# Two-choice expert rows: one result row per choice and token, and the engine of some low halves

### Which function is being tuned?

```python
xn = layernorm(x)
# linear attention, 32 heads of 64
q, k, v = relu(xn @ Wq), relu(xn @ Wk), xn @ Wv
kv = einsum('hsd,hse->hde', k, v)
a  = (q @ kv) / clip(q @ k.sum(seq), 1e-6) @ Wo + bo
# block 2: causal softmax attention (16 heads of 16) and a mixture of 8 experts, 2 per token
y  = xn + softmax_attention(rmsnorm(xn) * w_ln1) @ Wo2.T
m  = rmsnorm(y) * w_ln2
top_logits, top_idx = top_k(m @ Wr.T, 2); probs = softmax(top_logits)
moe = sum over the 2 choices: probs * (Wd[e] @ (silu(Wg[e] @ m) * (Wu[e] @ m)))
return x + a + (y + moe)
```

### What was edited?

The expert rows are no longer added in DRAM. A new DRAM tensor y_places has one row per choice and token (2 x 512), a region for rows of padding behind them, and each block's rows are scattered to it without addition and without waiting for the block before. out is no longer stored early: base becomes an addition of VectorE to the accumulator, and at the end both choices are read back and added (four back and four mix steps rather than two). Padding rows, which went to a shared region behind out, now each have a row of their own. The low halves of the linear attention's weights in chunks 0, 5, 6 and 7 move from GpSimd to VectorE. SCHEDULE is a new order of the steps.

```diff
+BACK_AFTER = NB - 3
+LOW_ON_DVE = (0, 5, 6, 7)
 SCHEDULE = """
-    ln0 ln1 xs xs xs xs xn ra ra xn xn xn wf x2T x2T W ra ra ra wf W xT xT qf W wf ra kf xb W part qf v part part vf
...
-    ws dn hT jT ws G U ws ws dn hT put q G kh put dn U o ws put oT put hT o o o W dn put back oT oT mix y back mix y
-    fin fin
+    ra ln0 ln1 xs xs xs ra xs xn xn ra ra xn xn wf x2T x2T W wf W xT xT qf kf ra ra W part kf part W qf v wf W part k
...
+    G ws xj q dn put U kh q ws hT jT G ew o o put U put ws ws dn hT put ws o G U o hT dn put dn put back back oT oT y
+    back mix back y mix mix fin mix fin
 """
 def takes_part(e, s):
...
+    if s[0] == "W":
+        return e in ("act", "dve" if s[1] in LOW_ON_DVE else "pool")
...
+        back = [xn2, raw_e[SLOT[BACK_AFTER]][:, 0:NT * D].rearrange("p (t d) -> p t d", t=NT)]
...
+        put = [sem(f"put{n}") for n in range(YR)]
...
-                    sp.dma_start(out[S:S + P], zeros[:]).then_inc(zeroed, 16)
-                elif kind == "base":
-                    w.on("dve", ("yf", 1))
-                    sp.dma_start(rows(out[0:S]), sof[:]).then_inc(base_stored, 16)
...
-                        sp.wait_ge(base_stored, 16)
+                        w.on("dve", ("base", 1))
...
                 elif kind == "back":
-                    n = s[1]
-                    sp.wait_ge(put, 16 * len(PUTS))
-                    w.on("pe", ("jT", NB - 1))
-                    sp.dma_start(back[:, 2 * n:2 * n + 2, :], rows(out[0:S])[:, 2 * n:2 * n + 2]).then_inc(back_in[n], 16)
+                    _, n, half = s
+                    for parity in range(YR):
+                        sp.wait_ge(put[parity], 16 * len(range(parity, NB, YR)))
+                    if n:
+                        w.on("dve", ("ws", BACK_AFTER, 2))
+                    else:
+                        w.on("pe", ("jT", NB - 1))
+                    sp.dma_start(back[n][:, 2 * half:2 * half + 2, :],
+                                 rows(y_places[n * S:(n + 1) * S])[:, 2 * half:2 * half + 2]).then_inc(back_in[n][half], 16)
...
-            def put_after(s):
-                n = PUTS.index(s)
-                if n:
-                    pool.wait_ge(put, 16 * n)
-                else:
-                    pool.wait_ge(base_stored, 16)
...
                     w.on("act", ("dn", j))
-                    put_after(s)
-                    pool.indirect_dma_start(out=out, out_offset=bass.IndirectOffsetOnAxis(ap=number_of[:, j:j + 1], axis=0),
-                                            in_=yb[:, j % YR], in_offset=None, compute_op=ALU.add).then_inc(put, 16)
+                    pool.indirect_dma_start(out=y_places, out_offset=bass.IndirectOffsetOnAxis(ap=number_of[:, j:j + 1], axis=0),
+                                            in_=yb[:, j % YR], in_offset=None).then_inc(put[j % YR], 16)
...
                 elif kind == "dn":
                     if j >= YR:
-                        act.wait_ge(put, 16 * (PUTS.index(("put", j - YR)) + 1))
+                        act.wait_ge(put[j % YR], 16 * (j // YR))
...
+                elif kind == "W":
+                    _, c, j = s
+                    last = rest(chunk_weight(1, c, j).rearrange("p c n -> p (c n)"), raw_a[:, j, :],
+                                chunk_weight(0, c, j).rearrange("p c n -> p (c n)"))
...
+                elif kind == "base":
+                    at = slice(2 * s[1], 2 * s[1] + 2)
+                    w.on("dve", ("yf", s[1]))
+                    add_free(s)
+                    last = nc.vector.tensor_tensor(acc[:, at, :], sof[:, at, :], acc[:, at, :], ALU.add)
...
                 elif kind == "places":
+                    nc.vector.tensor_scalar(place_of_y[:], share_of[:], -float(S), float(S), ALU.mult, ALU.add)
...
-                    nc.vector.tensor_copy(number_of[:], numbers)
+                    nc.vector.tensor_tensor(number_of[:], place_of_y[:], numbers, ALU.add)
...
-    out = nc.dram_tensor("out", [S + P, D], F32, kind="ExternalOutput").ap()
+    out = nc.dram_tensor("out", [S, D], F32, kind="ExternalOutput").ap()
+    y_places = nc.dram_tensor("y_places", [(TOP + 1) * S + NB * P, D], F32, kind="Internal").ap()
```

More of the change, by code:

```diff
@@ new lines @@
+    part k W v q vf ra W q kv part kv k part stack part kh vf v part part part v stack o S wf part o o o E q S k part
+    oT oT stack stack E q S T T E kv kv ra S ra kh T ra T AV E T o S W T AV E o T T AV S W W T E o AV T S T o AV ra E
+    T S W T T AV E v S T ra T E q AV S ew T E AV k S T T T E oT oT AV xb S ra T T AV E y ra S E y S T T E q AV S T T E
+    AV ra k S T T W ra AV E v T S W ra T AV T E kv T AV W S T ra T E AV kv S W W T E T k AV S T AV kh T E v S T W T E
+    v AV S AV E k S T T T E T o AV zero S E o T o T AV S E o kv S T T E kv AV S T T AV E T ra q S AV T W T E q T oT S
@@ new lines @@
+    ra kh AV oT T T E k AV T S ra AV E v T o W S o E ra T AV T o S T T E o AV T AV T foT ra AV v oT foT oT ws k yf yf
+    rms base y xm y base W mT mT W W ws q ra kv logits q kv rank top kh ew k v k scatter v scatter W o o o scatter
+    scatter ra o ra W kv scatter scatter ra W q scatter kv W q kh ws scatter xj oT k ra v ws W o k v oT xj o o xj o
+    tails kv jT kv jT oT kh ws G U ws ew jT ws G hT xj U places xj q ws ra dn hT ws ew ew G U ws jT xj ws dn ew oT hT
+    ws G xj U ws dn put ws ws xj jT ws hT y ra ws ra y W W G xj jT ew dn put put U ws W ew G jT U hT ws ra put jT ws q
@@ L89 @@
+    xj hT dn ws ew G U W ws dn xj put ws jT k hT ws k ws G put o o U ws ew jT dn ew W hT ws G U ew ws ws v v xj dn ws
+    hT jT G U ws jT xj o ws ew o hT dn ws ws kv xj G U ws dn oT oT ws G hT ws put U kv ew jT ws dn put hT put ws ws jT
+    G ws xj q dn put U kh q ws hT jT G ew o o put U put ws ws dn hT put ws o G U o hT dn put dn put back back oT oT y
+    back mix back y mix mix fin mix fin
 """
@@ L95, in order @@
     steps = {
-        **{s: [(s,)] for s in ("ln0", "ln1", "xb", "base", "zero", "rms", "xm", "logits", "top", "rank", "tails", "places")},
+        **{s: [(s,)] for s in ("ln0", "ln1", "xb", "zero", "rms", "xm", "logits", "top", "rank", "tails", "places")},
         **{s: [(s, t) for t in tiles] for s in ("xn", "xs", "wf")},
-        **{s: [(s, n) for n in range(2)] for s in ("xT", "x2T", "qf", "kf", "vf", "foT", "yf", "mT", "back", "mix", "fin")},
+        **{s: [(s, n) for n in range(2)] for s in ("xT", "x2T", "qf", "kf", "vf", "foT", "yf", "mT", "base", "fin")},
         "part": [("part", b, n, a) for b in range(2) for n, a in ((0, 0), (1, 0), (0, 1), (0, 2), (1, 1), (1, 2))],
@@ L105, in order @@
         "kh": [("kh", c) for c in chunks],
+        **{s: [(s, n, half) for half in range(2) for n in range(TOP)] for s in ("back", "mix")},
         "o": [("o", c, t) for c in chunks for t in tiles],
@@ L123 @@
 ENGINES = {
-    "ra": "sp", "part": "sp", "stack": "sp", "zero": "sp", "base": "sp", "tails": "sp", "xj": "sp", "back": "sp", "mix": "dve", "fin": "sp",
+    "ra": "sp", "part": "sp", "stack": "sp", "zero": "sp", "base": "dve", "tails": "sp", "xj": "sp", "back": "sp", "mix": "dve", "fin": "sp",
     "ln0": "dve act", "ln1": "dve", "xn": "dve", "xs": "dve", "xb": "pool", "wf": "act dve", "xT": "pe act dve", "x2T": "pe act dve",
-    "qf": "pe act dve", "kf": "pe act dve", "vf": "pe act dve", "W": "act pool",
[1 row of a table added]
     "k": "pe act dve", "v": "pe act dve", "q": "pe act dve", "kv": "pe act dve", "kh": "act dve", "o": "pe dve",
@@ L147, with adds @@
 NO_RING = ("S", "AV")
-PUTS = [s for s in ORDER if s[0] == "put"]
+def adds():
+    before, last = {}, {}
+    for s in OWN["dve"]:
+        if s[0] in ("base", "y", "mix"):
+            half = s[-1]
+            before[s], last[half] = last.get(half), s
+    return before, last
+ADD_BEFORE, ADD_LAST = adds()
 def banks():
@@ L170, with program @@
 BANK, BANK_BEFORE = banks()
-def program(nc, x, wa, wf, we, wr, w_ln1, w_ln2, bo, out, stack_store, x_places):
+def program(nc, x, wa, wf, we, wr, w_ln1, w_ln2, bo, out, stack_store, x_places, y_places):
     with ExitStack() as ctx:
@@ L214, in program @@
         number, first, second_share, more_share = (x_rows[:, :, D + n] for n in range(4))
-        blank = sb("blank", [P, XW - D])
+        blank = sb("blank", [P, NB, XW - D])
         warm = sb("warm", [P, 1])
@@ L295, in down @@
             return flat.rearrange("p (c n) -> p c n", c=IC)
-        xj = back = xn2
+        xj = xn2
+        back = [xn2, raw_e[SLOT[BACK_AFTER]][:, 0:NT * D].rearrange("p (t d) -> p t d", t=NT)]
         tails = sb("tails", [P, NB, XW - D])
@@ L324, in program @@
         share_of = sb("share_of", [P, NB])
+        place_of_y = sb("place_of_y", [P, NB])
         weight_row_f = sb("weight_row_f", [P, NB])
@@ L338, in program @@
         xj_in = [sem(f"xj_in{n}") for n in range(XR)]
-        base_stored, put, tails_in, stored = sem("base_stored"), sem("put"), sem("tails_in"), sem("stored")
-        back_in = [sem(f"back_in{n}") for n in range(2)]
+        tails_in, stored = sem("tails_in"), sem("stored")
```

(61 more changed lines are left out.)

3 lines of the change are left out of this document (removed), and 1 row of the table ENGINES.

### Where does the old version spend its time?

One profiled execution on the slowest core, in us unless ns is written; L12 is line 12 of the kernel. 1 busy time (PEld: TensorE's weight loads), 2 busy tenths in 40 slices (PEclk: granted clock), 3 DMA queues, 4 the chain that ended last, 5 costly groups with the idle time before them and its releaser, 6 DMA issues.

```text
span 326.0 us, 5766 instructions; the slowest of 8 cores (319.1 to 326.0 us)
## 1 busy us (share of the span) xinstructions
PE 286.7 (88%) x2253; PEld 256.9 (79%) x2253; DVE 256.9 (79%) x515; ACT 198.7 (61%) x381; POOL 101.0 (31%) x100
## 2 busy tenths in 40 slices
PE   0869999999999999999969968999599789898973
PEld 0659888999898788998969957988587678796963
DVE  3898987989898989867983928888796889797723
ACT  2735477686797778657621606487676778786410
POOL 5361331100151302014430360242554536453240
PEclk9998999999999999999976996999999999999978
DMA  7878985200041199702281024569999998994234
GB/s 150 211 212 220 273 228 130 66 0 2 2 131 33 40 224 76 218 2 96 68 220 70 35 98 68 208 196 269 293 257 238 290 318 245 247 261 151 32 34 129
DMA packets 24699, 49.22 MB, mean 151 GB/s; under 512 B 6240, under 2 KB 17504, under 8 KB 22368
## 3 DMA queue, kind: packets, MB, share of 16 engines
q0 software_dynamic: 4704, 26.63, 28.5%
q1 hardware_dynamic: 19968, 22.23, 27.9%
HBM read 39.49 MB, written 9.35 MB: 150 GB/s over the span
## 4 chain that ended last, share of the span: by engine, by line
PE 39%; DMA 26%; DVE 16%; ACT 10%; issue 4%; POOL 2%; another core or an unknown queue 1%; SPq 1%; POOLq 0%; DVEq 0%; ACTq 0%
PE ring L568 25%; DMA out<-sc,number_of 12%; DMA raw_e<-we,weight_row 5%; DMA pv<-we 5%; PE ring L675 4%; ACT sc L753 3%; PE ring L577 2%; DMA raw_a<-wa 2%; PE ring L666 2%; DVE minus_max L1008 2%; PE ring L631 2%; ACT qstack L753 2%; PE ring L689 2%; ACT Wa_hi L753 1%
## 5 line engine op out<-in xcount | busy, mean ns | idle before, releaser
L517 POOL TENSOR_TENSOR Wa_lo<-raw_a,Wa_hi 128x512 fp32r<-128x512 f32 x32 | 44.8, 1408 | 134.5 <-ACT Wa_hi L753 134.5
L556 POOL DMA_INDIRECT out<-sc,number_of x15 | 28.1, 1875 | 44.7 <-ACT qstack L753 14.7
L568 PE MATMUL ring<-Wa_hi,xT_hi 128*128 128x256 f32 x128 | 38.4, 300 | 3.3 <-POOL Wa_lo L517 3.3
L753 ACT ACTIVATE pv<-ring 128x512 f16<-128x512 f32 (+4 forms) x68 | 28.4, 451 | 15.0 <-PE ring L675 9.5
L753 ACT ACTIVATE sc<-ring,minus_max 128x512 f32<-128x512 f32 (+3 forms) x64 | 30.3, 528 | 10.9 <-DVE minus_max L1008 10.8
L568 PE MATMUL ring<-Wa_lo,xT_hi 128*128 128x256 f32 x128 | 36.8, 287 | 0.0
L568 PE MATMUL ring<-Wa_hi,xT_lo 128*128 128x256 f32 x128 | 36.7, 287 | 0.0
L753 ACT ACTIVATE kq_hi<-ring 128x512 fp32r<-128x512 f32 x32 | 19.0, 599 | 27.8 <-PE ring L568 18.1
L1012 DVE TENSOR_TENSOR pv<-ring,pv 128x512 f16<-128x512 f32 (+3 forms) x64 | 29.2, 482 | 1.5 <-ACT pv L753 1.3
L568 PEld LDWEIGHTS ring<-Wa_hi,xT_hi 128*128 128x128 f32 x128 | 25.1, 196 | 3.7 <-POOL Wa_lo L517 3.5
L1008 DVE TENSOR_REDUCE minus_max<-ring 128x2 f32<-128x1024 f32 (+3 forms) x32 | 26.1, 815 | 0.1
(11 more groups left out here) (232 smaller groups left out, 932.2 us busy)
## 6 DMA issues: line engine op xcount, KB each, us to landing
raw_a<-wa SPq DMA_DIRECT2D x32, 256.0 KB, 3.5
raw_e<-we POOLq DMA_DIRECT2D x3, 1536.0 KB
pv<-we POOLq DMA_DIRECT2D x3, 1536.0 KB, 9.2
tokens<-we POOLq DMA_DIRECT2D x2, 1536.0 KB
x_places<-zeros SPq DMA_DIRECT2D x1, 1920.0 KB, 15.5
xn<-x_places SPq DMA_DIRECT2D x15, 128.0 KB, 3.4
stack_store<-raw_e SPq DMA_DIRECT2D x12, 128.0 KB, 3.0
qstack<-stack_store SPq DMA_DIRECT2D x2, 768.0 KB, 7.3
```

What stands on the lines that cost most here:

```text
L517: last = nc.gpsimd.tensor_tensor(chunk_weight(1, c, j).rearrange("p c n -> p (c n)"), raw_a[:, j, :], chunk_weight(0, c, j).rearrange("p c ...
L556: pool.indirect_dma_start(out=out, out_offset=bass.IndirectOffsetOnAxis(ap=number_of[:, j:j + 1], axis=0), in_=yb[:, j % YR], in_offset=No ...
L568: last = nc.tensor.matmul(to, left(a, c), right(b, c), start=n == 0, stop=n == len(pairs) - 1)
L753: return nc.scalar.activation(to, src, func, **kw)
```

### How long did it take before?

| | |
|---|---|
| median of 3 runs | 328.68 us |
| the profiled execution's own time | 327.71 us |
| its span on the slowest core (core 5) | 326.0 us |
| spans of the 8 cores | 319.1 to 326.0 us |
| busy: PE / DVE / ACT / POOL | 286.7 / 256.9 / 198.7 / 101.0 us |
| DMA moved | 49.22 MB, mean 151 GB/s |

### Faster or slower?

Run time went down by 3.6%.

| | before | after |
|---|---|---|
| median device time | 328.62 us | 316.88 us |
| ratio (95% interval) | | 0.9639 (0.9616 to 0.9663) |
| spans of the 8 cores | 319.1 to 326.0 us | 306.6 to 314.7 us |
| slowest core: PE busy, PE idle | 286.7, 39.3 us | 282.2, 32.5 us |
| eight cores' median: first jT of PE (transposition of a block's rows, the start of the expert work) | 203.9 us | 193.0 us |

The kernel is 3.6% faster. The medians of the three bottom rows are taken over the cores of one execution each.

What follows compares the result with a forecast made beforehand. It took the expert stage from 195 us on as bound by full DMA engines, with chained scatter-adds in the waits. Terms 3 + 4 + 1.5 - 1.5 = 7 us gave 321.7; forecast 321.5 us, 313 to 328 in 8 of 10 cases.

Steps and rivals of the forecast that it cites:

- the tail: End of the kernel: 4 us of waits for earlier puts go, longer read-back and two mixes return 1; 3 us net.
- the traffic: Expert stage, DMA engines full: 2.1 MB less is 7.7 us at 274 GB/s; half counted, 4 us.
- the low halves: PE's 3.3 us wait for a GpSimd low half goes, 1 to 2 us net; VectorE's 10 us added work costs 1.5.
- The path that was named: Expert stage: scatter-adds into out each wait for the one before, 5.84 and 3.79 us; dn waits for row buffers behind them.
- 2.1 MB less for full DMA engines: From 195 us on: put reads, base store and zeros go; half of 7.7 us counted, since raw-weight buffers also limit loads.
- VectorE as a new bound: Rival: VectorE, 12.7 of 15 us busy at 230, bounds chunks 6 and 7; tail's saving lost, 331 us; over 1% slower 0.07.
- No change at the start and in the attention stages: Before the experts, which run from 195 us on: no change counted.

### Why the time fell as forecast, and why the sum was wrong

The forecast was 321.5 us in a range of 313 to 328; 316.9 us was measured. The direction and the range held, the terms of the sum did not: the tail (3 us) gave nothing, the traffic (4 us) at most 1.5, the low halves (nothing, net) 7, and the order of the steps, put at nothing, cost 3. That wrong terms added up to a time within the range is luck.

The main cause is that GpSimd's in-order queue, which issues the loads of expert weights, was freed of two things: sixteen low halves, and waits of puts (the scatters of result rows) for earlier puts. With the sixteen low halves moved and nothing else, the kernel before became 8.3 to 9.2 us faster; with plain, unchained scatters of result rows and nothing else, 5.7 to 8.6 us; with both and the old order 14.6 to 15.5 us (the ranges are over two ways to compare, by the kernel's median time or one die of cores, and by the mean over both dies of the slowest core; the median was 313.95 us). The new order of the steps gave nothing, but took 3 us back: 316.9 us. The last load of expert weights is issued at 283.4 us before and 271.8 us after (median of eight cores), and from there to the end all kernels but one take 36 to 38 us (33 with the chain put back alone). That load waits for work of its own stage too, so it marks how far the stage has got as much as it sets it. That the queue has a hand in it is seen where one thing was put back on it: the last load went out at 278.4 us with the low halves back, at 280.6 with the chain back, and at 290.7 with chain and additions back, where the kernel took 336.3 us, 19 us more than after. A part of what the low halves gave did not come by the queue but by VectorE (below).

- **The path that was named**, puts chained one behind the other and GpSimd waiting: right as a place, wrong in how it acts. It was priced as a tail, 4 us at the end with 1 returned. There the gain was nothing: 12.3 us from the last put to the end before, 13.6 after (eight cores' medians 13.1 and 13.2), as two results per token are read back. The chain acted earlier, in the loads that stood behind the puts. The Trainium skill, page "DMA: Bandwidth & Descriptors", section "Anatomy of one DMA — SWDGE (gpsimd) path", says that the DMA engines don't wait on semaphores, and that a wait is made by the issuing sequencer before dispatch. The trace agrees: with additions and chain put back GpSimd stood idle 4.14 us until an earlier put had landed, and the last load of weights went out only behind the put that had waited.
- **2.1 MB less for full DMA engines, 4 us**: this step failed. The traffic recorded is 49.22 MB before and 49.09 MB after; HBM reads rose by 0.5 MB, since additions don't appear as reads. With additions kept and only the chain gone the kernel took 318.4 us, 1.5 us more than after. There PE was busy all of the 60 us from 230 to 290 us at a DMA share of 0.90, where before it was busy 51.66 us at 0.95. So a DMA share of this height did not by itself hold PE up.
- **Low halves: 1.5 us gained, 1.5 lost on VectorE, net nothing**: the term that was mis-sized most. It measured 7 us with the other changes in place (323.8 us with the sixteen back on GpSimd) and 9.2 us alone. The forecast looked at PE's wait of 3.3 us for a low half and at VectorE's 10 us of added work. It didn't ask what stands behind a low half in GpSimd's queue: the load into tokens, issued at 213.98 us in the profile of before and at 185.24 us after. With the sixteen low halves moved alone this load came 0.6 us after the one before it, where 9.3 us lay between with two low halves that waited for ScalarE. The rest of its delay was in the load before it, which waited for VectorE. With the low halves of chunk 7 alone moved, the gain was 4.9 us (0.6 on one die, 5.9 on the other) though this load hardly moved (207.5 us, median; before 208.8).
- **VectorE as a new bound, 331 us**: didn't come. The sixteen low halves take 10.8 us of VectorE, yet its total went from 256.9 to 257.9 us only, as its other work became shorter. With the sixteen put back on GpSimd the total was 252.3 us, so in the same order the other work is 5 us shorter where GpSimd has less to do. The four instructions that scale the router's input took 4.36 us beside three low halves on GpSimd and 1.67 us without them, and they are on the path to the scatters. That is the second way in which the move paid; what part of the 8 to 9 us is its own was not measured. In the expert stage VectorE is busy 13.6 to 13.7 us of 15 while PE is busy 15.0.
- **No change at the start and in the attention stages**: missed. PE is busy 45.38 us between 50 and 100 us, where before it was busy 49.49, and with the old order of the steps put back the kernel was 3 us faster.

A part of the gain comes as clock. On the slowest core PE is busy 282.2 us rather than 286.7 for the same 2253 matmuls at a mean granted clock of 0.971 against 0.961; PE's idle time fell by 6.8 us. After a gap PE ran at half clock: from 195 to 200 us of the kernel after the granted clock was 0.50, after PE had waited 7.0 us. So a gap costs more than its length.

Open: why addition and chain together cost 19 us where the addition alone costs 1.5 and the chain alone 2 to 9. The puts were seen to be longer in issue (1.76 against 1.0 us, medians) and in landing (5.2 against 4.0 us, both chained), and the last load stands behind three of them in the new order; the sum of these was not worked out to the 7 us or more that are missing. Open too is how the gain of the low halves divides between GpSimd's queue and the shorter work of VectorE.

### What carries over to other kernels?

On an engine that both computes and issues DMA, list its queue in order and look for loads whose buffer is free but which stand behind somebody else's wait; price a moved instruction by what stands behind it and by what it slows beside it, not by its own time alone. What a chain of DMAs on such a queue costs depends on the order of the steps: additions and chain cost 19 us in the new order, and in the old one, with the same low halves on VectorE, about 6 us (15.5 less 9.2). Once queues are changed, try the old order again: here it was 3 us better than the new one.

### What did the runs show of the hardware?

VectorE instructions take up to 2.6 times as long beside tensor work of GpSimd: 4.36 against 1.67 us for the four that scale the router's input. Other groups show it as an average over instances beside GpSimd and others. By groups of the page (busy us, mean ns), before and after:

```profile
L898 DVE TENSOR_TENSOR kv_lo<-kv_sum,kv_hi 128x260 fp32r<-128x260 f32 x8 | 4.5, 558 | 1.4 <-ACT kv_hi L753 1.3
L1020 DVE TENSOR_TENSOR tokens<-fsum,frec 128x128 f32<-128x128 f32 x8 | 3.5, 438 | 0.3
```

```profile
L918 DVE TENSOR_TENSOR kv_lo<-kv_sum,kv_hi 128x260 fp32r<-128x260 f32 x8 | 3.4, 421 | 0.0
L1046 DVE TENSOR_TENSOR tokens<-fsum,frec 128x128 f32<-128x128 f32 x8 | 2.3, 292 | 0.3
L918 DVE TENSOR_TENSOR Wa_lo<-raw_a,Wa_hi 128x512 fp32r<-128x512 f32 x16 | 10.8, 685 | 0.1
```

These read both operands from SBUF. Those that read one operand from PSUM didn't change (the 16 that write v: 686 and 686 ns). The Trainium skill, page "SBUF — State Buffer", section "SBUF: two separate sides", says that VectorE and GpSimd share one pair of SBUF ports as an exclusive lock, which a VectorE instruction with two SBUF inputs takes as well when GpSimd reads SBUF. The trace agrees in which instructions are hit, with 558 against 421 ns and 438 against 292 ns on average.

Scatter-adds into DRAM were as good as free when nothing waited for them: 15 of 128 KB cost 1.5 us of 317, which is hardly resolved. GpSimd was busy 1.55 to 2.7 us for each, and from 0.97 us for a plain one. The Trainium skill, page "DMA: Bandwidth & Descriptors", section "Rules for kernel authors", says that an accumulating DMA reads its destination and writes it later. The read traffic recorded doesn't show this: 40.02 MB with 15 additions, 40.02 MB without. The packets do differ, 4,704 against 3,264 on that queue.

PE's clock falls after a gap in its work. In the kernel after:

```profile
core 0: us, PE busy (x) PEld busy (x) DVE busy (x) ACT busy (x) POOL busy (x), PEclk, DMA share, GB/s
185.00:190.00 5.00, 4.74 (x42) 4.54 (x40) 4.70 (x14) 1.86 (x4) 0.56 (x1) 1.00 0.92 286
190.00:195.00 5.00, 0.00 (x0) 0.00 (x0) 0.99 (x4) 0.06 (x1) 0.00 (x0) 0.88 1.00 275
195.00:200.00 5.00, 3.26 (x16) 3.26 (x17) 0.87 (x3) 1.05 (x3) 0.00 (x0) 0.50 0.77 186
```

PE waited for the token rows and came back at 0.50, which is 1.2 of 2.4 GHz.
